# Value products of two head pairs joined, and expert gates multiplied into the squared rows

## The edit

In attention the values of two head pairs (p and p + 1, p even) come from one product of 256 columns instead of two of 128. Eight jobs of two tiles replace four jobs of four tiles in each of two pairs; half of them run in the pair before and half in pair p itself, into one buffer that ScalarE overwrites tile by tile once its last reader is through.

In the experts the gates no longer multiply the results but the squared hidden rows. The gates are transposed on TensorE, copied by ScalarE, stored in memory and read back spread over 128 partitions; VectorE multiplies 12 of the 14 chunks by them. All 14 chunks then accumulate in one PSUM bank per 128 tokens, 14 products instead of 18, and VectorE adds the residual once. All relus go to ScalarE, transposes for the block after next come earlier, the residual is loaded by itself.

```diff
-    TURN, FIRST, LAST = 8, 20, 16
+    TURN, FIRST, LAST = 8, 16, 16
+    VALUES = GB
-        vx = m.sb("vx", [HALF, 2, TILES, 160])
+        vx = m.sb("vx", [HALF, TILES, 2, 160])
-            return [("first", p, j) for j in range(FIRST)]
+            return [("first", p, j) for j in range(FIRST + (VALUES if p % 2 == 0 else 0))]
...
+                def v(b):
+                    if p % 2:
+                        return f(FIRST + b)
+                    return [("first", p, FIRST + VALUES // 2 + b)] if p or not first else []
...
                     else:
+                        b = j - FIRST
+                        if v != "opening":
+                            act.wait_ge(outs, g * STEPS + (p - 1) * UNIT + 2 * b + 2)
                         ins = nc.scalar.activation(
-                            view(vx[:, s, 4 * (j - 16):4 * (j - 15), :], [[160, 4], [96, 2], [1, HD]]),
+                            view(vx[:, 2 * b:2 * b + 2, :, :], [[160, 4], [96, 2], [1, HD]]),
                             view(bank[0:HALF, :], [[128, 4], [HD, 2], [1, HD]]), ACT.Copy)
...
                     elif kind == "first":
-                        for t in range(4):
-                            cols = slice((4 * (j - 16) + t) * HALF, (4 * (j - 16) + t + 1) * HALF)
-                            out = bank[0:HALF, t * 128:(t + 1) * 128]
+                        for t in range(2):
+                            cols = slice((2 * (j - FIRST) + t) * HALF, (2 * (j - FIRST) + t + 1) * HALF)
+                            out = bank[0:HALF, t * 256:(t + 1) * 256]
                             parts = ((x0h, w0h), (x0l, w0h), (x0h, w0l), (x1, w1h), (x1, w1l))
                             for i, (x, w) in enumerate(parts):
-                                ins = nc.tensor.matmul(out, x[:, cols], w[:, 2, weights, :],
+                                ins = nc.tensor.matmul(out, x[:, cols], w[:, 2, weights:weights + 2, :],
                                                        start=(i == 0), stop=(i == len(parts) - 1))
...
+                    if j >= 0 and p % 2 == 0 and head == 0:
+                        k = order[v]["first", p, FIRST + b]
+                        pe.wait_ge(free[k % RING], through(base, v, "first", p, FIRST + b, k % RING) + PRIMED)
...
+        CHUNKS = [12, 13] + list(range(12))
+        SHARED = 2
+        ROUTE, PARTS, GATES, STATS, NORM, TURNS = 3, range(4, 8), 10, 8, 10, 12
+        AHEAD = 3
...
+                def spread_gates(k, s):
+                    sp.wait_ge(gateT_made, k + 1)
+                    sp.dma_start(gate_rows[s, :, :], gateT[:, :]).then_inc(gate_stored, 16)
+                    sp.wait_ge(gate_stored, k * 16 + 16)
+                    for h in range(2):
+                        half = EXPERTS // 2
+                        src = gate_rows[s, half * h:half * (h + 1), :]
+                        sp.dma_start(gates[:, s, half * h:half * (h + 1), :],
+                                     bass.AP(tensor=src.tensor, offset=src.offset, ap=[[0, 128], [BT, half], [1, BT]])
+                                     ).then_inc(gates_in[s][h], 16)
...
+                with sp.Fori(0, (BLOCKS - 1) // 2) as pair:
+                    for s in range(2):
+                        it = pair * 2 + s
+                        sp.wait_ge(norm_made, it + 2)
+                        load((it + 3) % BLOCKS, 1 - s)
+                        sp.wait_ge(acc_out[1 - s], pair * 16 + s * 16 + PRIMED)
+                        load_residual(it + 1, 1 - s)
+                        spread_gates(it + 1, 1 - s)
                         store(it, s)
...
+                    halves = {0: ((0, 128, 2 * i),), 1: ((0, 64, 2 * i), (64, 128, 2 * i + 1)), 2: ((0, 128, 2 * i + 1),)}[c]
+                    for lo, hi, e in halves:
+                        ins = nc.vector.tensor_tensor(hidden[lo:hi, s, j, :], hidden[lo:hi, s, j, :], gates[lo:hi, s, e, :], ALU.mult)
+                    ins.then_inc(gated, 1)
+
+                def sums(it, pair, s):
+                    dve.wait_ge(acc_in[s], pair * 16 + 16)
                     for t in range(TB):
...
+                        nc.vector.tensor_tensor(acc[:, s, t, :], y_bank[t][:, 0:DIM], acc[:, s, t, :], ALU.add).then_inc(summed, 1)
...
+                def turn_gates(k):
+                    pe.wait_ge(gate_made, k + 1)
+                    for t in range(TB):
+                        ins = nc.tensor.transpose(r_bank[0:EXPERTS, t * 128:(t + 1) * 128], gate[:, t, :], ident[:, :])
+                    ins.then_inc(gate_turned, 1)
...
+                def down_(it, s, n):
+                    j = CHUNKS[n]
+                    if n < SHARED:
+                        pe.wait_ge(squared, it * HT + n + 1)
+                    else:
+                        pe.wait_ge(gated, it * GATED + n - SHARED + 1)
+                    for t in range(TB):
+                        if n == 0:
+                            pe.wait_ge(summed, it * TB + t + 1)
+                        ins = nc.tensor.matmul(y_bank[t][:, 0:DIM], hidden[:, s, j, t * 128:(t + 1) * 128],
+                                               down[:, j, :], start=(n == 0), stop=(n == HT - 1))
+                        if n == HT - 1:
+                            ins.then_inc(down_done, 1)
...
+                        for q in range(0, HT, 2):
+                            for n in (q, q + 1):
+                                up(it + 1, 1 - s, n)
+                                if n == ROUTE:
+                                    route(it + 1)
+                                if n == GATES:
+                                    turn_gates(it + 1)
+                                if n == TURNS:
+                                    turn(it + 2)
+                            for n in (q, q + 1):
+                                down_(it, s, n)
```

More of the change, by code:

```diff
@@ L454, in attention_stage @@
         opening = turns + first_jobs(NEXT)
-        COST = {"turn": [10] * TURN, "first": [9] * 8 + [8, 8, 8, 5] + [8, 8, 8, 4] + [18] * 4,
+        COST = {"turn": [10] * TURN, "first": [9] * 8 + [8, 8, 8, 5] + [8, 8, 8, 4] + [10] * VALUES,
                 "last": [10, 9, 9, 6, 9, 9, 9, 5] + [7] * 8}
@@ L1060, in experts_stage @@
         w1h, w1l = m.sb("w1h", [128, HID + EXPERTS], fp32r), m.sb("w1l", [128, HID + EXPERTS], fp32r)
-        down = m.sb("down", [128, MLPS, 2, DIM])
-        hidden = m.sb("hidden", [128, HT, BT])
+        down = m.sb("down", [128, HT, DIM])
+        hidden = m.sb("hidden", [128, 2, HT, BT])
         relu = m.sb("relu", [128, 4, BT])
         odds = m.sb("odds", [128, BT])
+        gateT = m.sb("gateT", [EXPERTS, BT])
+        gates = m.sb("gates", [128, 2, EXPERTS, BT])
         bb, ranks = m.sb("bb", [128, EXPERTS]), m.sb("ranks", [128, EXPERTS])
@@ L1069, in experts_stage @@
         mv_made, sd_made = m.sem("mv_made"), m.sem("sd_made")
-        expo, sc, sb_, eq, first, left, second, weight = (m.sb(n, [128, TB, EXPERTS]) for n in (
-            "expo", "score", "biased", "eq", "first", "left", "second", "weight"))
-        gate = m.sb("gate", [128, 2, TB, EXPERTS])
+        expo, sc, sb_, eq, first, left, second, weight, gate = (m.sb(n, [128, TB, EXPERTS]) for n in (
+            "expo", "score", "biased", "eq", "first", "left", "second", "weight", "gate"))
         top = m.sb("top", [128, TB, 1])
@@ L1075, in experts_stage @@
         h_bank = [m.bank(f"h{i}") for i in range(2)]
-        y_bank = [m.bank(f"y{i}") for i in range(3)]
+        y_bank = [m.bank(f"y{i}") for i in range(TB)]
         r_bank = m.bank("r")
@@ L1119, in _ @@
                 sp.dma_start(raw1[:, EXPERTS * DIM:HID], w_fc_sh[C0:DIM, :]).then_inc(w_in, 16)
+                sp.dma_start(down[:, 0:12, :], w2.rearrange("e h d -> (e h) d").rearrange("(j q) d -> q j d", q=128)
+                             ).then_inc(w_in, 16)
+                sp.dma_start(down[:, 12, :], w_proj_sh[0:128, :]).then_inc(w_in, 16)
                 sp.wait_ge(down_cleared, 2)
-                even = w2.rearrange("(i two) h d -> two h i d", two=2)
-                by_parity = down[:, 0:EXPERTS, :, :].rearrange("p (i two) c d -> p two i c d", two=2)
@@ L1123, in _ @@
[L1123 to L1128, removed]
+                sp.dma_start(down[0:64, 13, :], w_proj_sh[128:DIM, :]).then_inc(w_in, 16)
@@ L1129, in _ @@
                 sp.dma_start(bb[:, :], bass.AP(tensor=balance_bias.tensor, offset=balance_bias.offset,
                                                ap=[[0, 128], [1, EXPERTS]])).then_inc(w_in, 16)
-                with sp.Fori(0, BLOCKS // 2) as pair:
+                load_residual(0, 0)
+                sp.wait_ge(norm_made, 1)
+                load(2, 0)
+                spread_gates(0, 0)
+                with sp.Fori(0, (BLOCKS - 1) // 2) as pair:
                     for s in range(2):
@@ L1154, in _, with squares @@
                                allow_small_or_imprecise_dtypes=True).then_inc(ranks_made, 1)
-                with pool.Fori(0, BLOCKS) as it:
-                    for n in range(HT):
```

(146 more changed lines are left out.)

146 lines of the change are left out of this document (64 added, 82 removed).

## What the kernel has to compute

```python
# attention: 12 heads of 64, relative tables added to keys and to values
qkv = (x @ qkv_w.T).reshape(b, n, 3, HEADS, HEAD_DIM).transpose(2, 0, 3, 1, 4)
q, k, v = (qkv[0], qkv[1], qkv[2])
attn = jnp.einsum('bhqd,bhkd->bhqk', q, k) * scale + jnp.einsum('bhqd,qkd->bhqk', q, r_p_k) * scale
attn = jax.nn.softmax(attn, axis=-1)
out = jnp.einsum('bhqk,bhkd->bhqd', attn, v) + jnp.einsum('bhqk,qkd->bhqd', attn, r_p_v)
h = h + out @ proj_w.T + proj_b
# experts: a shared one and 8 gated ones of width 192, the best 2 by score
scores = jax.nn.sigmoid(xf @ router_w.T)
_, idx = jax.lax.top_k(scores + balance_bias, K)
tw = jnp.take_along_axis(scores, idx, axis=-1)
tw = tw / (tw.sum(-1, keepdims=True) + 1e-20)
combine = (jax.nn.one_hot(idx, E, dtype=tw.dtype) * tw[..., None]).sum(1)
h1 = jnp.square(jax.nn.relu(jnp.einsum('nc,ech->neh', xf, w1)))
routed = jnp.einsum('nec,ne->nc', jnp.einsum('neh,ehc->nec', h1, w2), combine)
h = h + shared + routed
```

## Baseline

| what | before |
|---|---|
| time, median of 3 runs (lowest to highest) | 4823.09 us (4813.13 to 4823.2) |
| the profiled execution's own time | 4822.31 us |
| its span | 4820.6 us |
| TensorE products busy | 4384.5 us (91%), 30810 records |
| VectorE busy | 3036.6 us (63%) |
| ScalarE busy | 2333.0 us (48%) |
| GpSimd busy | 1228.3 us (25%) |
| granted TensorE clock, mean | 0.955 |
| experts, gated sum on VectorE, L1295 | 792 of 413 ns |
| experts, relu on VectorE, L1280, between 4000 and 4400 us | 88 of 555 ns |
| experts, relu on ScalarE, L1190 | 231 of 491 ns |
| experts, square on GpSimd, L1161 | 462 of 826 ns |

### Profiler output for the unedited kernel

The page is one execution under the profiler, slowest core; times in us unless marked ns, Lnnn a source line. Parts: engine busy times, 40 slices in busy tenths (PEclk is TensorE's granted clock), DMA queues, the critical chain, the costliest instruction groups (busy, mean ns, idle before and its releaser), DMA issues. The chain is left out here.

```text
span 4820.6 us, 91022 instructions
## 1 busy us (share of the span) xinstructions
PE 4384.5 (91%) x30810; PEld 4248.1 (88%) x30810; DVE 3036.6 (63%) x8013; ACT 2333.0 (48%) x6372; POOL 1228.3 (25%) x1418
## 2 busy tenths in 40 slices
PE   4777499899999999999989999999996899999999
PEld 4777399899899989989989989989995899999999
DVE  3556456666666656656665666666664677777776
ACT  2444366566566556656656666655662222222221
POOL 2112222122122222222212212212221333333333
PEclk8888699999999999999999999999997999999999
DMA  6442200000000000000000000000001000000000
GB/s 140 110 100 60 53 1 1 1 21 1 1 22 1 1 2 22 1 2 21 1 1 22 1 1 22 1 1 3 10 1 38 13 20 19 15 20 20 17 17 20
DMA packets 65161, 99.53 MB, mean 21 GB/s; under 512 B 3763, under 2 KB 60674, under 8 KB 61120
## 3 DMA queue, kind: packets, MB, share of 16 engines
q1 hardware_dynamic: 61312, 90.31, 7.4%
q0 software_dynamic: 944, 2.42, 0.3%
q10 hardware_dynamic: 2560, 2.36, 0.2%
HBM read 65.88 MB, written 29.20 MB: 20 GB/s over the span
## 5 line engine op out<-in xcount | busy, mean ns | idle before, releaser
L595 POOL TENSOR_TENSOR att_prob<-att_prob,att_total 99x396 f32<-99x396 f32 x768 | 650.0, 846 | 2400.9 <-DVE att_total L838 2400.9
L846 DVE TENSOR_REDUCE att_npeak<-att_s 99x2 f32<-99x396 f32 x768 | 436.4, 568 | 910.2 <-PE att_s L1015 908.3
L668 ACT ACTIVATE att_probT<-att_t 99x396 f32<-99x396 f32 x768 | 384.5, 501 | 947.7 <-PE att_t L984 945.2
L998 PE MATMUL att_o<-att_probT,att_vx 99*96 99x198 f32 (+1 forms) x3072 | 673.8, 342 | 33.6 <-DVE att_rx L831 32.7
L1015 PE MATMUL att_s<-att_kx,att_qx 96*99 96x198 f32 (+1 forms) x3072 | 655.3, 336 | 8.3 <-issue 5.8
L680 ACT ACTIVATE att_prob<-att_s,att_npeak 99x198 f32<-99x198 f32 x1536 | 635.2, 423 | 29.1 <-DVE att_npeak L846 26.7
L1383 PE MATMUL ffn_y<-ffn_down,ffn_hidden 128*128 128x192 f32 x3564 | 633.9, 328 | 4.7 <-DVE ffn_acc L1295 2.8
L1383 PEld LDWEIGHTS ffn_y<-ffn_down,ffn_hidden 128*128 128x128 f32 x3564 | 585.0, 190 | 26.4 <-DVE ffn_acc L1295 25.4
L1161 POOL TENSOR_TENSOR ffn_hidden<-ffn_relu 128x384 f32<-128x384 f32 x462 | 378.8, 826 | 704.7 <-ACT ffn_relu L1190 397.9
L998 PEld LDWEIGHTS att_o<-att_probT,att_vx 99*96 99x96 f32 (+1 forms) x3072 | 498.9, 181 | 65.8 <-issue 34.1
L1015 PEld LDWEIGHTS att_s<-att_kx,att_qx 96*99 96x99 f32 (+1 forms) x3072 | 515.4, 168 | 23.4 <-issue 9.4
(11 more groups left out here) (201 smaller groups left out, 9003.9 us busy)
## 6 DMA issues: line engine op xcount, KB each, us to landing
tok_pixels<-in_x SPq DMA_DIRECT2D x24, 1568.0 KB
ffn_hid<-hidden SPq DMA_DIRECT2D x34, 288.0 KB, 2.9
att_xres<-hidden SPq DMA_DIRECT2D x8, 1188.0 KB
hidden<-att_xres SPq DMA_DIRECT2D x8, 1188.0 KB
out_hidden<-ffn_acc SPq DMA_DIRECT2D x33, 288.0 KB, 2.3
hidden<-tok_rows SPq DMA_DIRECT2D x8, 1176.0 KB
att_oT<-in_L_attn_qkv_w ACTq DMA_DIRECT2D x1, 1536.0 KB, 11.2
tok_posb<-in_L_tok_pos_embedding POOLq DMA_DIRECT2D x1, 1176.0 KB, 42.1
```

Of the source, the lines that this page charges most:

```text
L595: nc.gpsimd.tensor_tensor(prob[:, i % 2, :, :], prob[:, i % 2, :, :], view(total[:, i % 2, :], [[1, 2], [0, NTOK]]), ALU.mult).then_inc(pr ...
L668: nc.scalar.activation(probT[:, i % 2, :], t_bank[0:HALF, 0:2 * NTOK], ACT.Copy).then_inc(probT_made, 1)
L846: nc.vector.tensor_reduce(npeak[:, i % 2, :], s_bank[i % 2][0:HALF, 0:2 * NTOK].rearrange("p (h k) -> p h k", h=2), AX.X, ALU.max, negate= ...
L998: ins = nc.tensor.matmul(o_bank[0:M, 0:NTOK], vx[:, p % 2, 2 * b + k, v0:v0 + M], probT[:, j % 2, k * NTOK:(k + 1) * NTOK], start=(k == 0) ...
```

## On the chip

New time over old: 0.956, so faster.

| what | before | after |
|---|---|---|
| time, median of the runs beside each other | 4818.11 us | 4604.41 us (4600.29 to 4612.88) |
| ratio to before | | 0.956, 95% interval 0.9538 to 0.9583 |
| attention, first score product to last projection, by the traces | 3109.3 us | 3060.1 us |
| experts, first up product to the end | 1079.4 us | 922.3 us |
| a block of the experts | 32.12 us | 27.40 us |

The change made the kernel 214 us faster; 4611 us was forecast. But the two halves did not divide as forecast: by the traces, whose spans differ by 210 us, attention gave 49 us and the experts 157.

The account below looks back on a forecast made before the run. The prediction took TensorE to bound both attention and experts. From 4823 us it subtracted 105 us for attention and 107 us for the experts, giving 4611 us, between 4555 and 4700 us with 8 chances in 10.

Parts of the forecast that it names:

- TensorE bounds both stages: Attention and experts: TensorE busy 757.80 of 800 us in attention, and nearly all of each 32.14 us expert block.
- The cost of joined value products: Attention: 256-column products every 0.12 us or so, against 90 ns for 128 columns; 116 us off TensorE.
- Attention keeps 105 of the 116 us: Attention: of 116 us taken off TensorE, some 105 us should reach the end.
- about 10 us will be lost to waits for the single value buffer: Attention: the only loss subtracted from the 116 us taken off TensorE, leaving some 105 us.
- The experts give 3.4 us a block: Experts: 3.4 us saved in each of 33 blocks, 112 us, less 5 us in the first block.
- perhaps 0.3 us: Experts, per block: gain from two fewer alternations between up and down products and from the earlier transposes.
- The gates through memory would be in time: Experts: gates stored and read back within some 14 us; if 7 us late every block, 231 us lost, about 4842 us.
- The 5 us that the first block was to lose: Experts, first block: 5 us lost because its gates go through memory with nothing beside them.

## Looking back

### Why the total came out as forecast, and its two halves did not

The total, 4611 us forecast and 4604.41 measured, agrees by luck: two misses cancelled, 56 us too little from attention and 50 too much from the experts. The main cause of the gain is TensorE work left out of two stages that it bounds: twelve of 54 down products per expert block, worth 3.76 us a block when they were put back (4739.93 us against 4604.41), and half of the value products of attention, worth 103 us between two kernels with the projection job placed alike. Of these 103 us the change as made lost 54 again, to the placing of jobs.

**TensorE bounds both stages: right.** Issuing the twelve products twice cost their full time, and moving one job of attention, with no work removed, took 60 us off by taking a wait from TensorE. With that move the wait ahead of the weighing grew (27.4 to 61.7 us), so in attention TensorE bounds the stage only while the other engines' results come in time.

**The cost of joined value products: right.** 120 ns each was estimated for 256 columns; the timeline shows 0.60 us for five, where 128 columns took 90 ns. The short product paid for more than its columns. With the projection job placed alike in both kernels, TensorE's busy time in attention fell by 114.6 us, against 116 forecast. The Trainium skill ("TensorE: Matmul & The Clock Gate", section "Back-to-back issue gap") says that the spacing in a stream of loads and products is set by both and gives about 81 ns for 128 columns; this trace, with 90 ns, agrees in kind and is a little higher.

**Attention keeps 105 of the 116 us: wrong.** The failed step is "about 10 us will be lost to waits for the single value buffer" as the only loss of the sum. Attention shrank by only 49 us (3109.3 to 3060.1), and with the changed attention alone the whole kernel took 4771.14 us, 54 us less than before. TensorE's idle time in attention grew by 46 us (159.1 to 205.3), and its busy time fell by only 95.5 us. No wait of TensorE there names the value buffer. What was lost went to the placing of jobs. Changing the job costs and the number of jobs shifted the steps at which later jobs fall. The first projection job came to stand in one step with the last relative-value job, whose result it reads by way of VectorE, in all 48 pairs instead of 16 (the very last pair, closed job upon job, among them in both); TensorE's wait there grew from 26.0 to 82.7 us. The first relative-value job slid from step 4 to step 3, too early for VectorE's copies: 34.2 us, new. A third wait of 32.6 us, ahead of the query relatives, went away. The move of the projection job by one step gave 60 us (4544.42 us), the first relative-value and last query jobs another 22 (4522.62 us). A wait cost more than its length: with the three jobs moved, TensorE's idle time in attention fell by 57 us and its busy time by another 33, for the same products, as the granted clock rose from 0.97 to 0.98; behind some of the waits it had stood at 0.50, the 1.2 GHz level, where four weighing products took 1.53 us instead of 0.84. The prediction had no term for the clock. With the projection job placed alike, old and new value products differ by 103 us of attention, and the idle time by 11.6. So the arithmetic and even the size of the loss were sound for jobs that stay in place; what was missed is that the diff's table of costs and its order of jobs are not neutral.

**The experts give 3.4 us a block: direction right, size wrong.** They gave 4.72 (32.12 to 27.40). The terms as written down, 3.6 for the products, 0.3 gained and 0.3 lost, make 3.6 and not 3.4. The mis-sized term is "perhaps 0.3 us" for two fewer alternations and the earlier transposes. Two groups of down products at 1.81 us are 3.62; some 1.1 us is left, and that after what the three gate transposes cost. The rows of one block of the kernel before show it. Its first up product behind the transposes starts 2.35 us after six down products and not 1.81, a wait of 0.54; with the transposes one chunk later the changed kernel had this wait again and lost 0.47 us a block. Two groups of down products start 0.35 and 0.42 us after the last up product and not 0.17, and each holds the next up product for 1.92 us and not 1.81: 0.65 us of waits for the gated sums, which the prediction did not count. Two alternations at 0.14 are 0.28. Together 1.47 us, less 0.33 for the gate transposes, is 1.14 and fits what is left. Only the products and the transposes were tested by a run; the waits for the gated sums and the alternations are read from the trace.

**The gates through memory would be in time: right.** Their loads land 5.0 us after issue (at most 6.2), and the down products have no idle time ahead of them at all. The gates did not land late, the way in which the change could have cost time. The 5 us that the first block was to lose did not show either: from its first up product to its first down product it took 28.7 us before and 29.4 after.

### What to carry to other kernels

When jobs are spread over steps by a table of costs, list the step of each job before and after a change of that table, and look at each pair of jobs where one reads what another engine makes of the other: they need a step between them. Here that list was worth 82 us, more than half as much again as the 49 us that the joined products had brought. Where a product streams few columns, measure what it costs beside a longer one: 256 columns took 180 ns here as two products and 120 ns as one. A wait of TensorE can cost more than its length, as the products behind it may run at a lower granted clock. A total that agrees with its forecast says little on its terms, so compare each stage.

### What the runs showed of the hardware

VectorE's multiplication of two SBUF tiles takes 557 ns in the median for 384 columns (516 to 1182), GpSimd's square of the same size 0.83 us, but both take longer when they run at once. Timeline of VectorE and GpSimd in the changed kernel:

```profile
4000.12 1.65 DVE L1336 TENSOR_TENSOR ffn_hidden<-ffn_hidden,ffn_gates 64x384 f32<-64x384 f32 x2
4000.14 2.32 POOL L1197 TENSOR_TENSOR ffn_hidden<-ffn_relu 128x384 f32<-128x384 f32 x2 [2.03 <-ACT ffn_relu L1226]
...
4003.27 0.56 DVE L1336 TENSOR_TENSOR ffn_hidden<-ffn_hidden,ffn_gates 128x384 f32<-128x384 f32 x1
...
4007.55 0.83 POOL L1197 TENSOR_TENSOR ffn_hidden<-ffn_relu 128x384 f32<-128x384 f32 x1 [2.00 <-ACT ffn_relu L1226]
```

Where they overlap, two multiplications take 1.65 us and two squares 2.32 us, in the mean 0.83 and 1.16. GpSimd's mean over the stage rose from 826 to 910 ns. The down products never waited for either, so it cost nothing here.

After the first product in fp32r behind a stretch in float32 the next one starts 0.31 us later instead of 0.17 us: each alternation costs about 0.14 us. The kernel before:

```profile
4005.07 0.47 PE L1372 MATMUL ffn_h<-ffn_x0h,ffn_w0h 128*128 128x384 f32 x1
4005.38 0.34 PE L1372 MATMUL ffn_h<-ffn_x0l,ffn_w0h 128*128 128x384 f32 x1
```

TensorE's granted clock stood at 0.50 (1.2 GHz) right behind a wait of 1.55 us in attention and at 1.00 (2.4 GHz) behind another of 1.52 us. So the length of a wait alone did not settle it. The mean of the stage was 0.97 with these waits and 0.98 with the three jobs moved, which took most of them away.
